# Load order, queues and buffers of an offset convolution, and the place of the range reductions and the drain in a loop over nine taps

**Profiler page.** One profiled execution on the slowest core, in us unless ns is written; L12 is line 12 of the kernel. 1 busy time (PEld: TensorE's weight loads), 2 busy tenths in 40 slices (PEclk: granted clock), 3 DMA queues, 4 the chain that ended last, 5 costly groups with the idle time before them and its releaser, 6 DMA issues. The chain is left out here.

```text
span 4422.1 us, 79670 instructions
## 1 busy us (share of the span) xinstructions
PE 3601.9 (81%) x31951; PEld 1514.1 (34%) x31951; DVE 3299.8 (75%) x4298; ACT 1317.4 (30%) x2222; POOL 1529.2 (35%) x995
## 2 busy tenths in 40 slices
PE   4999999999998999898989898989899953444413
PEld 2434343434343434343434343434343421112200
DVE  3969696969696969696969696969695944777764
ACT  1323232323232323232323232323232301534428
POOL 2626262626262626262626262525262210000000
PEclk9999999999999999999999999999999976666655
DMA  2020202020202020202020202020202038100119
GB/s 54 22 54 22 54 22 55 22 55 22 55 22 54 22 55 22 55 22 54 22 54 22 55 22 55 21 55 21 55 11 51 11 61 166 37 16 15 52 49 384
DMA packets 103461, 218.45 MB, mean 49 GB/s; under 512 B 46727, under 2 KB 84103, under 8 KB 95327
## 3 DMA queue, kind: packets, MB, share of 16 engines
q1 hardware_dynamic: 89237, 173.59, 14.8%
q10 hardware_dynamic: 13760, 38.94, 5.0%
HBM read 74.13 MB, written 60.87 MB: 31 GB/s over the span
## 5 line engine op out<-in xcount | busy, mean ns | idle before, releaser
L1051 DVE TENSOR_TENSOR prods<-pb,windows 128x896 f32<-128x896 f32 x1792 | 1835.5, 1084 | 131.0 <-PE pb L1286 108.9
L1308 PE MATMUL po<-prods,w 64*64 64x448 f32 x14784 | 1755.6, 544 | 15.4 <-ACT taken L781 7.4
L1286 PE MATMUL pb<-parts,sel_p 64*64 64x448 bf16 x7168 | 794.3, 369 | 60.1 <-DVE prods L1051 56.7
L1308 PEld LDWEIGHTS po<-prods,w 64*64 64x64 f32 x14784 | 645.6, 135 | 342.1 <-issue 148.1
L645 POOL TENSOR_SCALAR x_bin<-x_in,bin_s,bin_t 64x784 bf16<-64x784 f32 x240 | 715.9, 2983 | 46.6 <-issue 46.6
L1286 PEld LDWEIGHTS pb<-parts,sel_p 64*64 64x64 bf16 x7168 | 233.6, 105 | 876.5 <-DVE prods L1051 711.4
L781 ACT ACTIVATE taken<-po 64x448 f32<-64x448 f32 x224 | 120.7, 539 | 1065.7 <-PE po L1308 1064.4
L1381 PE MATMUL po<-prods,wdyn 128*64 128x448 f32 x1792 | 353.8, 545 | 15.9 <-DVE x_cur L996 8.0
L654 POOL TENSOR_TENSOR rest<-hat 64x448 f32<-64x448 f32 x112 | 127.5, 1138 | 536.5 <-ACT hat L740 536.5
L1228 PE MATMUL po<-x_bin,w 128*64 128x448 bf16 x2880 | 285.7, 354 | 0.0
L1242 PE MATMUL po<-windows,w 128*32 128x448 f32 x2016 | 279.7, 555 | 5.0 <-DVE windows L923 4.0
(11 more groups left out here) (178 smaller groups left out, 4018.0 us busy)
## 6 DMA issues: line engine op xcount, KB each, us to landing
x_in<-in_x SPq DMA_DIRECT2D x112, 224.0 KB, 2.7
x_scratch<-x_cur SPq DMA_DIRECT2D x16, 1568.0 KB, 5.1
out<-y SPq DMA_DIRECT2D x16, 1568.0 KB, 17.7
front<-x_scratch SPq DMA_DIRECT2D x12, 1568.0 KB, 13.3
prods<-windows ACTq DMA_DIRECT2D x128, 97.5 KB, 7.3
prods<-windows SPq DMA_DIRECT2D x128, 97.5 KB, 7.6
parts<-high SPq DMA_DIRECT2D x448, 14.0 KB, 1.8
parts<-mid SPq DMA_DIRECT2D x448, 14.0 KB, 1.8
```

Source lines behind the costliest of these rows:

```text
L1051: v.tensor_tensor(duo_slots(c, t).rearrange("p h (r c) -> p h r c", c=W), pb2[(i * BC + c * NDUO + t) % 2][:, :, 0:CH] .rearrange("p h (r ...
L1286: last = mm(bank(i, n, place(t, half))[s * C:(s + 1) * C, :], sel_p[rows_of, 8 * s + t % 8, :], parts[number % 2][rows_of, t // 8, :], sta ...
L1308: last = mm(po[s != half][half * C:(half + 1) * C, 0:CH], w1[rows_of, k, :], at_q, start=q == half, stop=q == NGROUPS - 1)
```

**Starting point.**

| | before |
|---|---|
| median of 3 runs | 4425.0 us |
| the profiled execution, time | 4423.86 us |
| its span | 4422.1 us |
| granted TensorE clock, mean | 0.911 |
| busy: PE, DVE, ACT, POOL | 81%, 75%, 30%, 35% |
| blocks one to three end | about 3630 us |
| offset stage: first load issued, first load of the next stage issued | 3635.72, 3763.56 us |

**Reference program.**

```python
avgmap = jnp.mean(x, axis=1, keepdims=True)
maxmap = jnp.max(x, axis=1, keepdims=True)
catmap = jnp.concatenate([maxmap, avgmap], axis=1)
off = conv3x3(catmap, w_off) + b_off                    # 18 maps: dy, dx of 9 taps
py = ys + ki - 1.0 + dy
px = xs + kj - 1.0 + dx
vals = _bilinear_gather(catmap, py, px)                 # zero outside of the map
conv = jnp.einsum('bckhw,ock->bohw', vals, w_def.reshape(1, 2, 9)) + b_def
bnout = batch_norm(conv) * gamma + beta
return x * sigmoid(bnout)
```

**Change tried.** In `offsets`: the constants `b`, `place_of` (one transfer for seven) and `w` are issued first, `w` on ScalarE's queue; of each group's nine shifted loads five go on SyncE's queue (taps 0 to 4) and four on ScalarE's (taps 8 to 5), for all five groups; `low_bound` comes behind ten loads on SyncE's queue; groups 2 to 4 write their offsets into the shifted-map tiles of groups 0 to 2, so that no group waits for a store. In `sampling`: the range reductions of tap k+2 stand behind the near rows of tap k, ahead of the tests for far rows and columns, where those of tap k+1 stood at the head of tap k; TensorE's transpose stands behind all chunks; and the copy of the image signals by itself, with no drain behind it.

```diff
+TAPS_A, TAPS_B = [0, 1, 2, 3, 4], [8, 7, 6, 5]
...
-        off = [ctx.enter_context(nc.sbuf_tensor(f"off{n}", [M, HW], F32)) for n in range(2)]
+        off = [ctx.enter_context(nc.sbuf_tensor(f"off{n}", [M, HW], F32))[:, :] for n in range(2)]
+        off += [t[:, 0:HW] for t in im[:-2]]
...
-        def load(engine, g):
+        def load(engine, g, taps):
...
-            for tap in range(9):
+            for tap in taps:
...
             def _(sp):
-                load(sp, 0)
-                sp.dma_start(w[:, :], a["w_off"]).then_inc(s_w, 16)
                 sp.dma_start(b[:, :], a["b_off"]).then_inc(s_w, 16)
-                for n in range(QN):
-                    sp.dma_start(place_of[n * OFFC:(n + 1) * OFFC, :],
-                                 a["gvec"][0:1, 21:21 + OFFC].rearrange("a b -> b a")).then_inc(s_w, 16)
+                here = a["gvec"]
+                sp.dma_start(place_of[:, :], bass.AP(tensor=here.tensor, offset=21, ap=[[0, QN], [1, OFFC], [1, 1]]))\
+                  .then_inc(s_w, 16)
+                load(sp, 0, TAPS_A)
+                load(sp, 1, TAPS_A)
...
                 for g in range(2, NG_OFF):
-                    load(sp, g)
+                    load(sp, g, TAPS_A)
...
             def _(act):
-                load(act, 1)
-                act.wait_ge(s_w, 16 * (2 + QN))
+                act.dma_start(w[:, :], a["w_off"]).then_inc(s_w, 16)
+                for g in range(NG_OFF):
+                    load(act, g, TAPS_B)
+                act.wait_ge(s_w, 16 * 3)
...
-                    if g >= 2:
-                        act.wait_ge(s_st[g % 2], 16 * (g // 2))
...
             def _(pool):
...
-                pool.drain().then_inc(s_held, 1)
+                for k in range(2):
+                    pool.drain().then_inc(s_held, 1)
...
                 def ends_back(k):
                     pe.wait_ge(s_end, k + 1)
+                    if k > 0:
+                        pe.wait_ge(s_lim, k)
...
                 ends_back(0)
+                ends_back(1)
...
                         chunk(rows, rows.stop - rows.start, i % LATE)
-                        if i == 1:
-                            ends_back(k)
...
                         chunk(slice(r, r + ROWS), ROWS, n)
-                ends_back(TAPS)
+                    ends_back(k + 1)
+                ends_back(TAPS + 1)
...
                 limits(1)
+                dve.wait_ge(s_held, 2)
+                range_ends(1)
...
                         odd = dve.value_load(parity[0:1, bass.ds(k, 1)], min_val=0, max_val=1)
-                        dve.wait_ge(s_held, k + 2)
-                        range_ends(bass.ds(after, 1))
...
+                        dve.wait_ge(s_held, k + 3)
+                        range_ends(bass.ds(after, 1))
                         dve.wait_ge(s_hat, NHAT * k + NHAT)
                         far_rows(WY, xlo, WY + 3)
...
                         v.tensor_copy(centre[:, EARLY_ROWS:, :].rearrange("p (n r) c -> p n r c", n=LATE),
-                                      pi[:, :, 0:CH].rearrange("p n (r c) -> p n r c", c=W))
-                        dve.drain().then_inc(s_seam, 1)
+                                      pi[:, :, 0:CH].rearrange("p n (r c) -> p n r c", c=W)).then_inc(s_seam, 1)
```

More of the change, by code:

```diff
@@ L1472, in offsets @@
         s_cl = sem("offsets_bounded")
-        s_st = [sem(f"offsets_stored{n}") for n in range(2)]
+        s_st = [sem(f"offsets_stored{n}") for n in range(NG_OFF)]
         def cols(c):
             return slice(c * CH, (c + 1) * CH)
-        def load(engine, g):
+        def load(engine, g, taps):
             src = cat_dram[firsts[g]:firsts[g] + QN].rearrange("n m r c -> (n m) (r c)")
-            for tap in range(9):
+            for tap in taps:
                 first = tap // 3 * MW + tap % 3
@@ L1514, in _ @@
             def _(pe):
-                pe.wait_ge(s_w, 16 * (2 + QN))
+                pe.wait_ge(s_w, 16 * 3)
                 shifted = [t[:, :].rearrange("p (r c) -> p r c", c=MW)[:, :, 0:W] for t in im]
@@ L1536, in store @@
                     act.dma_start(off_dram[firsts[g] + new:firsts[g] + QN].rearrange("n c f -> (n c) f"),
-                                  off[g % 2][new * OFFC:, :]).then_inc(s_st[g % 2], 16)
+                                  off[g][new * OFFC:, :]).then_inc(s_st[g], 16)
                 for g in range(NG_OFF):
-                    if g >= 2:
-                        act.wait_ge(s_st[g % 2], 16 * (g // 2))
                     for c in range(NCH):
@@ L1544, in _ @@
                         act.wait_ge(s_cv, n + 1)
-                        nc.scalar.activation(off[g % 2][:, cols(c)], pq[n % 8][:, 0:CH], ACT.Identity,
+                        nc.scalar.activation(off[g][:, cols(c)], pq[n % 8][:, 0:CH], ACT.Identity,
                                              bias=b[:, :]).then_inc(s_of, 1)
@@ L1549, in _ @@
                 store(NG_OFF - 1)
-                for n in range(2):
-                    act.wait_ge(s_st[n], 16 * len(range(n, NG_OFF, 2)))
+                for n in range(NG_OFF):
+                    act.wait_ge(s_st[n], 16)
             @block.vector
@@ L1561, in _ @@
                     for c in range(NCH):
-                        here = off[g % 2][:, cols(c)]
+                        here = off[g][:, cols(c)]
                         dve.wait_ge(s_of, g * NCH + c + 1)
@@ L1792, in _ @@
                 for k in range(3):
-                    v.memset(slot3[:, k:k + 1], (k + 1) % 3)
+                    v.memset(slot3[:, k:k + 1], (k + 2) % 3)
                 v.memset(one[:, :], 1.0)
```

**Forecast.** Neither changed stage was taken as bound by TensorE: VectorE, ScalarE and transfers in turn end the offset stage, VectorE paces the taps. 16 + 18 = 34 us off 4425.0 gives 4391 us, range 4377 to 4406.

**Effect.** Faster: a run takes 0.95% less time than it did.

The changed kernel took 4384.05 us (median of four runs, 4378.05 to 4386.06) against 4426.91 us for the kernel before in the runs made beside it: a ratio of 0.9905, 95% interval 0.9888 to 0.9921. That is 42.9 us, 1.0%, faster.

A forecast was written before the change was run, and what follows sets the result against it.

The forecast's parts named there:

- the taps: Tap loop, paced by VectorE: net 2.6 us saved for each of eight repeats, 21 less about 3, so 18 us.
- the offset stage: Offset convolution: waits for stores go, low_bound lands up to 12 us later, last store at about 3741, 16 us saved.
- Behind the copy: Tap boundary, copy start to limits: 11.87 us become about 7.6, four register loads showing at 2.7 us; 4.3 saved.
- Ahead of the copy: Tap boundary: reductions now precede the copy, only half of 3.88 us of branches covers them; 1.7 us back.
- The start and the end of the loop: First and last tap of the tap loop: about 3 us taken off the 21 us gain of the eight repeats.
- the delay: Offset stage: low_bound shares the transfer engines with ScalarE's queue and so comes up to 12 us later.
- The way to slower: Offset stage: low_bound lands behind all shifted maps, last store 32 us later, 4439 us in all; slower given 0.02.

The follow-up runs named there:

- The kernel with only this part: Tap loop as after the change, offset stage as before it, against the kernel before: 4396.25 us against 4427.1, ratio 0.9934.

**Why the prediction was right, and which two of its sizes were not.**

**The main cause.** The kernel is 42.9 us faster mainly because VectorE's drain behind the image copy is gone, at eight boundaries between taps: the loop's branch and its register loads now run beside the 2.96 us copy and no longer behind it. With the drain put back alone the tap stage took 518.5 us, without it 494.8, before the change 527.0: 24 of the 32 us of that stage. The rest of the 32 is the new place of the range reductions and their transposes (8 us): with only the drain taken out the tap stage took 502.5 us. The offset stage gave 10 us more, because no group waits for a store any longer.

**Direction and time.** 4391 us were forecast and 4384.05 measured, within 4377 to 4406. The forecast was 34 us of gain, and 42.9 came. Two terms were off, one each way: the taps gave 14 us more than forecast and the offset stage 6 us less. That the time fell well within the range is in part luck, as the taps' error alone would have put it at the lower end, 4377 us.

**Behind the copy: right.** The prediction said that 11.87 us from copy start to limits would become 7.6, with the branch under the copy and four register loads laid bare at 2.7 us. Measured are 7.56 us at that boundary, and 12.1 to 7.6 us on average over the eight. The loads can be read too: with the drain, branch and all six loads leave 7.38 us of idle time, where branch and two loads left 4.89 before the change, so four loads cost 2.5 us.

The Trainium skill, on the page "Perfetto Trace Analysis", section "DVE / Act Engine Instruction", has the sequencer push such an instruction into a queue and go on with the next one while it is executed. This case's traces agree: the idle time behind the copy is 4.60 us without the drain and 7.38 us with it.

**Ahead of the copy: the step that failed.** The prediction let "only half of the 3.88 us of branches" cover the moved reductions, and took 1.7 us back per tap. At the boundary that was read, the idle time ahead of the copy fell from 3.88 to 0.80 us as reductions of 3.59 us went in, so that 3.88 us from the last addition to the copy became 4.30: 0.4 us came back. Over all eight repeats 4.5 us were saved behind the copy and the gain was 4.2 us each, not 2.6, so 0.3 us came back on average and not 1.7. The tests for near rows, which still stand ahead of the reductions, fit under the last row's 0.98 us addition: the reductions follow it without a gap. So nearly all of the 3.88 us belonged to what stands behind the new place, the tests for far rows and columns and a drain, and most of it ran beside the reductions. The start and the end of the loop cost 1.4 us net, not 3. The tap stage therefore gave 32.2 us where 18 were forecast. The kernel with only this part was 30.9 us faster.

**Offset stage: mechanism right, a size wrong the other way.** The waits for stores were said to go, and they went; `low_bound` was said to come up to 12 us later and the last store 16 us earlier. `low_bound` came 15.1 us later, and the stage was 9.8 us shorter. The 35 chunks of VectorE took their 45 us behind it. The mis-sized term is the delay: the last store forecast at 3741 us holds only 8 us of it, and the full 12 would have meant a last store at 3745 and 12 us of gain. With the loads issued as before the change but a buffer for each group, the stage was 12.5 us shorter than before and the kernel's ratio to before 0.9908, against 0.9905 of the whole change. So the buffers are the whole gain of this stage, and the new order of the loads, constants first and every group's maps over two queues, brought nothing as it was: it let TensorE start 15 us earlier on work that had to wait for `low_bound`. With `low_bound` issued ahead of the maps the stage was another 11.5 us shorter, though its own landing moved by only 19.3 us and the first maps landed 32 us later. Its last group's maps landed at 80.0 us of the stage, against 94.4 with the old loads, so the spread over two queues may help once `low_bound` comes first; no run tells it apart from the place of `low_bound`.

The Trainium skill, on the page "Trainium Kernel Development and Optimization", section "Key Constraints", says that transfers from all queues "run on the same 16 DMA engines and interleave", and that issuing from several only saves issue time. The traces agree on the engines: over the first 20 us of the stage their busy share is 0.84 with the new order and 0.88 with the old one. These are rows of the windows view (stretch, its length, busy us and count of PE, PEld, DVE, ACT and POOL, granted clock, DMA share, GB/s), first of the changed kernel:

```profile
3638.00:3658.00 20.00, 0.00 (x0) 0.00 (x0) 12.29 (x1) 0.29 (x1) 9.57 (x1) 0.50 0.84 123
3658.00:3678.00 20.00, 10.53 (x18) 4.89 (x19) 0.00 (x0) 5.08 (x8) 0.00 (x0) 0.67 0.89 129
```

and of the kernel with the old loads and new buffers:

```profile
3637.00:3657.00 20.00, 0.00 (x0) 0.00 (x0) 12.29 (x1) 0.00 (x0) 9.57 (x1) 0.50 0.88 108
3657.00:3677.00 20.00, 2.76 (x4) 1.51 (x5) 0.00 (x0) 0.93 (x2) 0.00 (x0) 0.50 0.87 109
```

The engines are about equally busy in both, and 15 to 20 GB/s more are moved in these 40 us with the new order. This is not two queues against one: in the first 20 us both queues carry loads in both kernels. Rows of the DMA view for these 20 us (packets, MB, share; q1 is SyncE's queue, q10 ScalarE's), first of the changed kernel:

```profile
q10 hardware_dynamic: 352, 1.52, 50.1%
q1 hardware_dynamic: 413, 0.95, 34.3%
```

and of the kernel with the old loads and new buffers:

```profile
q10 hardware_dynamic: 152, 1.06, 47.9%
q1 hardware_dynamic: 160, 1.09, 39.5%
```

Why the rate differs wasn't tried, and the end of the stage did not come earlier for it.

**The way to slower.** `low_bound` behind all shifted maps, at 4439 us, did not happen: it landed ahead of the third group's. But the delay was of the kind named: it is why this stage gave 10 us and not 16.

**What to carry to other kernels.**

Where a loop on an engine has a drain ahead of its branch, price the branch and the register loads behind it, and ask whether the last operation can signal by itself: here it was worth 3 us a turn. Idle time marked "issue" is room for work that is ready, and which side of it a test stands on decides how much: look at which instructions stand ahead of the new place and which behind. When several inputs share busy transfer engines, issue first the one that all of the pacing engine's work needs. Judge an order by when the last of the inputs of its first piece has landed, and then by whether the later pieces' inputs keep up: here the order with the earlier start (51.0 against 54.3 us) had the later end (105.9 against 100.3 us), because the last maps came at 94.4 us and not at 80.0.

**What the hardware showed that was not expected.**

- Tests that choose nothing are dear here: 3.3 to 6.0 us of idle time stand ahead of the image copy in the taps before the change, with no work between the last addition and the copy. Moving the reductions in left 0.65 to 2.2 us of it in the taps without far columns. Whether it is the tests' number, the size of the code that they jump over or the drain ahead of the copy that costs this wasn't told apart.
- Branches and register loads ran beside VectorE's work wherever work was queued: 7.4 us of them stood behind the 2.96 us copy with the drain, and without it only 4.60 showed.
- Making a transfer first moved more than its own bytes would suggest: `low_bound`, 1.5 MB in four loads, ahead of the first maps put the first group's landing from 22.3 to 54.3 us. At the 125 GB/s that were moved in 20 us at the start of that stage its bytes take about 12 us (an estimate).
